# The squares of the hyperbolic stage's first eight chunks made by ScalarE

### What does this kernel compute?

```python
def poincare_distance(x, y, c):
    ...
    denom = jnp.maximum((1.0 - c * xnsb) * (1.0 - c * ynsb), EPS)
    arg = jnp.maximum(1.0 + 2.0 * c * diff_norm_sq / denom, 1.0 + EPS)
    return 1.0 / sqrt_c * jnp.arccosh(arg)
...
dist = poincare_distance(q_h, k_h, c)
scores = -beta_pos * dist - attention_bias
weights = jax.nn.softmax(scores, axis=-1)
...
out_tan = jnp.einsum('bhst,bhtd->bhsd', weights, v_tan)
```

### What does the change do?

ScalarE makes the squares of chunks 0 to 7, each pair directly in front of its root, out of the `a` slots into the `y` slots, and waits for its own squares on a semaphore of their own. VectorE no longer makes the squares of chunks 0, 1, 3, 4, 5 and 7, nor GpSimd those of 2 and 6. From chunk 8 on the division is as before. The load of the output weights counts on the semaphore of the input weights, which takes the place of one that was used for it alone.

```diff
@@ -966,6 +966,8 @@
 WIDE = 2
 SQUARES = "DDPD"
 
+FIRST = 8
+
...
-        names = ("scal_loaded scal chain w_loaded wo_loaded zeroed xn_done xT_done xT_copied proj_done tok_copied "
+        names = ("scal_loaded scal chain w_loaded zeroed xn_done xT_done xT_copied proj_done tok_copied "
...
@@ -1091,7 +1093,7 @@
 
         def by(c):
 
-            return SQUARES[c % len(SQUARES)]
+            return SQUARES[c % len(SQUARES)] if c >= FIRST else "A"
 
         def squared(c):
 
@@ -1300,7 +1302,7 @@
             sp.wait_ge(S["av_done"], av(CHUNKS))
-            sp.dma_start(wo_sb, w_o.rearrange("(c p) n -> p c n", p=P)).then_inc(S["wo_loaded"], 16)
+            sp.dma_start(wo_sb, w_o.rearrange("(c p) n -> p c n", p=P)).then_inc(S["w_loaded"], 16)
@@ -1661,6 +1663,11 @@
 
             def root(c):
                 for i in range(c, c + WIDE):
+                    if by(i) == "A":
+                        first_use(act, Y_SLOTS[i])
+                        act.wait_ge(S["a_ready"], i + 1)
+                        nc.scalar.activation(y_slot(i), a_slot(i), ACT.Square).then_inc(S["sq_A"], 1)
+                for i in range(c, c + WIDE):
                     act.wait_ge(S["sq_" + by(i)], squared(i))
                 y = y_slot(c, WIDE)
                 nc.scalar.activation(y, y, ACT.Sqrt, bias=-1.0).then_inc(S["root_done"], 1)
@@ -1808,7 +1815,7 @@
 
             pe.wait_ge(S["o_done"], (HEADS - 1) * 4)
             out_transposes(HEADS - 1)
-            pe.wait_ge(S["wo_loaded"], 16)
+            pe.wait_ge(S["w_loaded"], 32)
```

More of the change, by code:

```diff
@@ L1041, in stage_attn_b @@
         wo_sb = tiles[:, 7, 0:KC * D].rearrange("p (c n) -> p c n", c=KC)
-        names = ("scal_loaded scal chain w_loaded wo_loaded zeroed xn_done xT_done xT_copied proj_done tok_copied "
+        names = ("scal_loaded scal chain w_loaded zeroed xn_done xT_done xT_copied proj_done tok_copied "
                  "sq_done nsq_done root_all x_all th_all ra_done raT_done raT_copied ra_stored ra_loaded0 ra_loaded1 "
                  "factors_done pool_step stack_done grpT_done grp_copied "
-                 "x_saved row_saved0 row_saved1 v_saved1 factors_saved1 qk_loaded v_loaded v_ready scores_done scores_read a_ready sq_D sq_P "
+                 "x_saved row_saved0 row_saved1 v_saved1 factors_saved1 qk_loaded v_loaded v_ready scores_done scores_read a_ready sq_A sq_D sq_P "
                  "root_done sum0 sum1 sum2 sum3 sum4 sum5 sum6 sum7 ln_done w_done av_done "
```

### What did one profiled run look like?

How to read it: one execution, slowest core, us unless ns; L and a number is a source line. 1 busy time by engine, 2 the same in 40 slices (tenths; PEclk the granted TensorE clock), 3 DMA queues, 4 the chain that set the end, 5 groups by cost and what they waited for, 6 DMA issues and landing times. The chain is left out here.

```text
span 5744.2 us, 68969 instructions
## 1 busy us (share of the span) xinstructions
PE 4105.5 (71%) x22020; PEld 1826.6 (32%) x22020; DVE 4724.3 (82%) x7143; ACT 4453.8 (78%) x3416; POOL 1435.7 (25%) x1260
## 2 busy tenths in 40 slices
PE   8999999999999998855555555555555555555547
PEld 4555555555555555611111110111011111111105
DVE  7666666766666666699999999999999999999966
ACT  4555555555555555559999999999999999999994
POOL 0000000000000000034444444444444444444320
PEclk9999999999999999966667677767766676667668
DMA  1000000000000000279998989899999999999881
GB/s 40 5 6 5 5 5 5 5 5 5 5 5 5 6 6 1 79 175 189 186 198 186 198 185 198 186 198 186 197 187 198 186 198 186 198 186 198 184 193 63
DMA packets 149377, 639.49 MB, mean 111 GB/s; under 512 B 32662, under 2 KB 74840, under 8 KB 79064
## 3 DMA queue, kind: packets, MB, share of 16 engines
q0 software_dynamic: 73728, 536.90, 46.6%
q1 hardware_dynamic: 75224, 97.37, 5.1%
HBM read 70.22 MB, written 27.13 MB: 17 GB/s over the span
## 5 line engine op out<-in xcount | busy, mean ns | idle before, releaser
L1500 DVE SCALAR_TENSOR_TENSOR b_tiles<-b_ra_rep,b_cap,psum 128x1024 f32<-128x1024 f32 x1024 | 1261.0, 1271 | 56.4 <-PE psum L1761 54.1
L1761 PE MATMUL psum<-b_qT,b_kT 126*128 126x512 bf16 x2048 | 815.8, 509 | 683.7 <-DVE b_tiles L1500 680.4
L679 DVE CUSTOM_DVE_ANT_0 a_srow<-psum,a_bias 128x512 f32<-128x512 f32 (+3 forms) x1280 | 725.6, 607 | 497.6 <-PE psum L860 494.5
L738 ACT ACTIVATE a_pT<-psum 128x512 f32<-128x512 f32 (+3 forms) x1056 | 511.6, 527 | 661.0 <-PE psum L872 660.7
L1774 PE MATMUL psum<-b_tiles,b_v_aug 128*32 128x512 f32 x2752 | 524.8, 849 | 485.8 <-ACT b_tiles L1675 485.8
L1507 DVE TENSOR_SCALAR b_tiles<-b_tiles 128x2048 f32<-128x2048 f32 x512 | 767.3, 1499 | 4.4
L872 PE MATMUL psum<-ident,a_srow 128*128 128x128 f32 x4352 | 625.7, 280 | 70.5 <-DVE a_pT L551 32.9
L1666 ACT ACTIVATE b_tiles<-b_tiles 128x4096 f32<-128x4096 f32 x172 | 613.1, 3610 | 19.9 <-DVE b_tiles L1106 19.0
L756 ACT ACTIVATE a_srow<-a_srow,a_nmax 128x1536 f32<-128x1536 f32 (+15 forms) x512 | 610.3, 1197 | 23.1 <-DVE a_nmax L685 21.2
L1761 PEld LDWEIGHTS psum<-b_qT,b_kT 126*128 126x128 bf16 x2048 | 156.6, 110 | 1474.1 <-DVE b_tiles L1500 1115.2
L860 PE MATMUL psum<-a_k,a_q 64*128 64x512 f32 (+3 forms) x2560 | 624.7, 573 | 0.0
(11 more groups left out here) (221 smaller groups left out, 5242.0 us busy)
## 6 DMA issues: line engine op xcount, KB each, us to landing
b_tiles<-b_tiles POOLq DMA_DIRECT2D x344, 1024.0 KB, 13.1
X<-b_tiles POOLq DMA_DIRECT2D x168, 1024.0 KB, 13.1
b_ra_rep<-ra_scratch SPq DMA_DIRECT2D x32, 1024.0 KB, 9.9
row_scratch<-b_tiles SPq DMA_DIRECT2D x6, 2048.0 KB, 16.2
b_qk_raw<-row_scratch SPq DMA_DIRECT2D x31, 304.0 KB, 2.8
b_v_raw<-row_scratch SPq DMA_DIRECT2D x31, 136.0 KB, 8.6
X<-in_x_dram SPq DMA_DIRECT2D x8, 512.0 KB, 6.6
a_wqk<-in_wqk_dram SPq DMA_DIRECT2D x32, 128.0 KB, 2.6
```

The costliest lines, as they stand in the source:

```text
L679: nc.vector.tensor_tensor_reduce(out=srow[:, n % ROWS, h, a:z], in0=bank(c % 2 * 2 + h, 0, z - a), in1=bias[:, h, off + a:off + z], scale= ...
L1500: nc.vector.scalar_tensor_tensor(out=a[:, s * HALF:(s + 1) * HALF], in0=ra_rep[:, j, s * HALF:(s + 1) * HALF], scalar=cap[:, j, k:k + 1], ...
L1761: last = nc.tensor.matmul(half_ps(s)[:, i * BANK:(i + 1) * BANK], kT[:, j, k * P:(k + 1) * P], qT[:, j, cs], start=True, stop=True)
```

### What were the times without the change?

| | us |
|---|---|
| median of 3 runs | 5746.22 (5745.38 to 5751.06) |
| the profiled execution | 5745.98 |
| its span in the trace | 5744.2 |
| VectorE busy in the span | 4724.3 (82%) |
| ScalarE busy in the span | 4453.8 (78%) |
| TensorE busy in the span | 4105.5 (71%) |
| GpSimd busy in the span | 1435.7 (25%) |

### Faster or slower?

New time over old: 0.997, so close to no change.

With the change the kernel takes 5730.54 us (median of 9 runs, 5726.88 to 5731.78), against 5747.46 us before (9 runs, 5743.66 to 5751.94): 16.9 us less, ratio 0.997 with a 95% interval of 0.9962 to 0.9979. The forecast was 5729 us.

What follows compares the result with a forecast made beforehand. The prediction took ScalarE to bound the running hyperbolic stage, so only an earlier start saves time: 17.8 us less about 1 for transfers, so 17 us earlier, giving 5729 us, range 5723 to 5738.

Steps and rivals of the forecast that it cites:

- ScalarE bounds the stream, so only its start can give time: Hyperbolic stage once running: ScalarE busy 398.51 of 400 us, VectorE 384.34; time saved only by bringing ScalarE there earlier.
- The gain is VectorE's time up to the square of chunk 11: Start of the stage: VectorE reaches that square, for which ScalarE's sixth root waits, 17.8 us earlier.
- Its size: VectorE up to the square of chunk 11: six squares of 2.20 us, 13.2 us, plus 4.6 us from one clamp.
- GpSimd's square lengthens a clamp: Beside GpSimd's square of chunk 2, VectorE's clamp took 5.83 instead of 1.22 us; moving the square saves 4.6 us.
- The idle time of ScalarE takes its eight squares: ScalarE in the start: eight added squares, half a root's 3.62 us each, 14.5 us, fit its idle time.
- The transfers cost about 1 us: Start: accumulating transfers need 13.1 us and may hold up the first logarithm, then chunk 11, by a microsecond or so.
- The other side, 5761 us by squares that meet no idle time: ScalarE's start: squares wait behind logarithms and exponentials, so ScalarE carries all 14.5 us more; 5761 us; slower given 0.03.

### Why was the prediction right?

The prediction said 5729 us, 17 less than the kernel before had shown then (5746.22); measured were 5730.54 us, 16.9 less than the kernel before beside it. Words used below: the stream is the run of the 512 chunks of the hyperbolic stage; for each, VectorE's `argument` reads the scores out of PSUM its clamp finishes them, and the square follows; ScalarE's sixth root is that of chunks 10 and 11.

- **ScalarE bounds the stream, so only its start can give time.** Right. ScalarE was busy 398.5 of 400 us in the middle of the stream before and after, and what was gained by its sixth root, that of chunks 10 and 11, was still there at the last exponential 3000 us later: 18.2 us at the root, 18.4 at the exponential, both counted from the stream's start.
- **The gain is VectorE's time up to the square of chunk 11.** Right, and this is the main cause of the outcome: up to that square VectorE had less to do, and ScalarE, which waited for it, got there 18.2 us earlier. With the squares left on ScalarE and six squares more put on VectorE in the old places the kernel took 5742.36 us, so that of 16.9 us about 11 were given back by VectorE's load alone. The start of ScalarE's first root does not set the gain: with only GpSimd's two squares moved that root started as late as before (21.8 us after the stream's start) and 5.7 us were gained at the sixth; with only the first four squares moved it started as early as with all eight (14.6 us) and 10.8 of 18.2 us were gained.
- **Its size.** The prediction had 17.8 us: 13.2 for six squares and 4.6 for the clamp of chunk 3. It measured 18.2, because two small terms were missed: the clamp of chunk 7 was held up by GpSimd too (2.40 us before, 1.23 after, so 1.2 more to gain), and six clamps start 0.11 us later for having nothing between them and the instruction whose output they read (0.7 less).
- **GpSimd's square lengthens a clamp.** Right. With only GpSimd's two squares moved the clamps of chunks 3 and 7 took 1.25 and 1.23 us, where they had taken 5.83 and 2.40, and the kernel 5740.48 us, 7.6 less than the kernel before beside it, with 5.7 us gained at the sixth root. The Trainium skill says in "GPSIMD Engine Reference", section "Specifications", that the two engines share SBUF interfaces, with contention for VectorE's instructions "in a 2-port perf mode or with two SBUF inputs". The traces agree as far as they go: before the change three clamps ended 1.09 us behind the end of the square that GpSimd made beside them, while the `argument`, which has one input from PSUM, took 2.46 us also beside a GpSimd square (2575.34 to 2577.80 us before the change, the square running from 2575.50). Which mode the clamp runs in no run here shows.
- **The idle time of ScalarE takes its eight squares.** Right. The prediction priced them at 14.5 us from half a root each; they took 15.0 us (four of 1.90 to 1.91 us alone, four in two pairs of 3.69). ScalarE's waits from the last instruction ahead of the stream to the sixth root fell to 19.2 us (7.63 + 5.30 + 2.64 + 0.70 + 0.36 + 2.54; the 2.64 us are for TensorE), where they had been 52.6 (24.04 + 13.34 + 2.98 + 5.64 + 0.24 + 6.34): 33.4 us less idle, of which 15.0 went into squares and 18.2 into the gain. For the squares the Trainium skill, "ScalarE: Activation LUTs", section "What ACT_TABLE_LOAD costs", gives 186 ns plus 0.833 ns for each element of a row for an ACTIVATE with immediate scale and bias, by which an estimate for 2048 elements is 1.89 us. The traces agree, with 1.90 to 1.91 us for a square by itself.
- **The transfers cost about 1 us.** This step missed. The only wait for an accumulating transfer was 0.36 us ahead of the first logarithm, and the idle time behind it covered it; VectorE met none up to chunk 12. That the forecast still lay within 2 us is in part luck. Without this term and with the two small ones the sum would have been 18.2 us and not 17, and it is only because 1.3 us of the 18.2 are not found in the median (16.9) that the sum looks exact: in the profiled pair the stream started 0.9 us later and the piece behind its last exponential took 1.6 us longer. The change is not shown to cause that: over six kernels these two places scatter by 3.8 and 2.4 us with no order in it.
- **The other side, 5761 us by squares that meet no idle time.** It did not come, but its mechanism is real and near. With the squares of chunks 8 to 11 moved to ScalarE as well, 7.4 us met the 2.54 us of idle time that were left, and the root of chunks 10 and 11 came 4.8 us later than with eight; the kernel took 5734.19 us, 3.7 more by the medians, 3.0 more against the kernel before beside each. A milder form of the mechanism shows in the change itself: the copy that waits 2.64 us for TensorE stands ahead of the square of chunk 2, whose clamp had long ended (2492.42 against 2496.12 us), but idle time lay behind it.

### What carries over to other kernels?

Work may be put on the engine that bounds a stream, as long as it lies in the idle time of the start: compare the sum of that engine's waits up to the last one for the relieved engine with the work added, and stop when that last wait is used up (here 2.54 us were left after eight squares, and with four more, 7.4 us, the kernel lost 3 to 4 us). The gain is then not the idle time but what the relieved engine no longer does up to the instruction that ends the last wait. Read the neighbours too: two squares of GpSimd that were themselves off the path held VectorE up for 5.8 us of the 18.2.

### What did the runs show of the hardware?

- An instruction of VectorE can be held for as long as one of GpSimd runs, though neither waits for the other on a semaphore: the clamp of 128x2048 took 1.22 us alone, 2.35, 2.40 and 5.83 us beside GpSimd's multiply, and ended 1.09 us behind it in all three cases. With twelve squares on ScalarE, where the first GpSimd square came with more GpSimd work right behind it, one took 6.27 us and ended at 2562.77 us, 1.09 us behind the end of two casts in that work (2561.68).
- The one of 5.83 us had started before the multiply did by the records (2500.65 against 2501.15), 0.8 us after GpSimd had begun to issue two transfers (2499.86, 1.90 us); what held it in that first half microsecond stays open. Issuing transfers by itself does not: with only GpSimd's two squares moved, the clamp that started 0.8 us after the same issue began (2499.73 against 2498.93) took 1.25 us.
- Changing to another set of functions cost ScalarE 1.28 to 1.30 us in the start of the stream: after the change a root ended at 2529.35, the table load started at 2529.37 and the logarithm at 2530.66.
